# Filler ahead of the wait for the solved rows, modulation columns first, clears and key products shared out, in a two-layer transformer block on eight cores

## Chip, cores and metric

One Trainium2 chip; the same program runs on all 8 cores, one batch element each, with nothing exchanged between them. The time is the device time in microseconds of the slowest core.

## What is computed

For each of the 8 elements (x: 512 tokens x 128 channels, c: 128 numbers):

```python
mod = (silu(c) @ wmod).reshape(8, 6, 1, 128)          # sa, ca, ga, sb, cb, gb
h = layernorm(x) * (1 + ca) + sa
x = x + ga * gated_delta_rule(h)                      # 16 heads of 8, l2-normed q and k
#   per step t: S = a*(S - b*(S k) k^T) + b*v k^T;  o = S q;  a, b = sigmoid(h @ Wg.T + bg), ...
h = layernorm(x) * (1 + cb) + sb
x = x + gb * block(h)      # rmsnorm, softmax attention (16 heads), router top 2 of 8 experts, shared expert
```

ga and gb are kept at least 0.25 from zero.

## The kernel before

The program is written by hand: each engine has its own instruction list and everything is ordered by semaphores. All of the change lies in the first layer, whose recurrence is turned into chunk algebra. The 512 tokens are 8 segments of 64 (L), each of 8 chunks (N) of 8 tokens (C). On the 128 partitions stand 8 segments x 16 heads ("lanes"). R = 16 is a row of value and key parts side by side.

**Start.** SyncE loads x, the projection weights and biases, then the rest; ScalarE's queue loads c and the first 256 columns of wmod (line 772), whose product with silu(c) (line 1357) gives shift and scale. TensorE runs filler multiplies (`keep_warm`, line 1349) before and after it: their result is never read. VectorE takes statistics and normalises four tiles (line 1024) once GpSimd has the roots (lines 616 to 621); TensorE transposes them (line 1362), ScalarE modulates them into hT (line 781).

**Projections, products.** TensorE makes gates (line 1387, through the helper line 1370), keys (1390), keys and values by token (1395) and queries (1397). For every chunk the products of all key pairs (kk) and query-key pairs (qk) at distance k = 0 to 7 are needed: 64 chunks x (8 - k) elements each, written along diagonals of 8x8 tables. VectorE makes kk (line 1043), GpSimd qk (line 649); TensorE sums them over a head (line 1370, `by_head`). The tables must be zero elsewhere, so both are cleared early (lines 629, 777, 1008, 1025). `lanes_of` (line 1403) turns keys, values and queries into lanes. VectorE builds decays dm and gm (lines 1033, 1034), inverse squared norms (`inverse_squared_norms`, lines 1045 to 1049), scaled write gates brk, the key rows (line 1056) and value rows (line 1065) of wz. GpSimd scales the mask bdm (line 648) at the place DECAY_MASK_AT of the qk loop.

**Solve and transfers.** VectorE solves a triangular system in place in wz (lines 1067 to 1073, 14 operations, signal s_wz) and makes transfer products tb for two halves of four chunks (line 1080), of which it adds two pairs (1085) and GpSimd three pairs of the other half (683). GpSimd, after kd, gdiag, gmq, dmq, qg and am (lines 651 to 664) and the constant `place` (667 to 672), makes eight output-factor products pp once s_wz is there (line 677). TensorE's list is: seven filler multiplies behind the wait for s_wz (lines 1439, 1440), transfers 0 (1441, 1453), output factors 0 (1463, 1465), transfers 1, output factors 1. Then VectorE scans chunk states (1094, 1096), GpSimd makes state products (698), and TensorE sums them (1492). Segment carries, the output projection and the second layer follow, all behind that.

A float32 multiply shows as two TensorE instructions. GpSimd's and VectorE's `link` makes the next operation wait for the one before.

## Time and profile before

| | us |
|---|---|
| three runs | 254.59, 255.28, 256.03 (median 255.28) |
| the profiled execution | 255.69 |
| its span (slowest core, core 2) | 253.9 |
| spans of the eight cores | 244.2 to 253.9 |

Busy shares of core 2: PE 83%, VectorE 68%, GpSimd 59%, ScalarE 45%. Shares are means over stages, so what bounds a stage is read from the chain that ended last and from the timelines of single engines. In those, a group that waited has its idle time and what ended it in brackets. The program's names differ a little from the tiles: "tb" also holds kk_prod, "amp" also qk_prod, and "rojections_then_products" the projections and later the output-factor products. Filler multiplies appear under line 1349 and `by_head` under line 1370.

### The profile page before, as it was taken

Reading aid. Unit: us, or ns where it says so; the run is one execution under the profiler, and the core shown is the slowest. Engines: PE = TensorE matmul, PEld = TensorE weight load, DVE = VectorE, ACT = ScalarE, POOL = GpSimd, SP = SyncE. Lnnn points to the kernel's source line nnn. Section 1 sums busy time; section 2 is a strip of 40 time slices with the busy share of each in tenths; the row PEclk is TensorE's granted clock in tenths of the full one; section 3 lists DMA queues with packets and bytes.
Section 4 is the critical chain, followed back from the end, with each engine's and each line's share of the span. In section 5 each row is a group of like instructions: output and inputs, shape, how many; then the busy total and the mean of one; then the engine's idle time right before and its main releaser. Section 6 shows DMA issues by size and latency. Waiting matters only on the chain.

```text
span 253.9 us, 3983 instructions; the slowest of 8 cores (244.2 to 253.9 us)
## 1 busy us (share of the span) xinstructions
PE 211.6 (83%) x1368; PEld 139.9 (55%) x1377; DVE 172.6 (68%) x369; ACT 113.4 (45%) x221; POOL 150.6 (59%) x236
## 2 busy tenths in 40 slices
PE   7789827999999976987637999999989739789994
PEld 6656603445764566843213444444545629689982
DVE  6786799949783626053854788778895285983991
ACT  2554320010100016143633788788789357564761
POOL 4918889976563499220041767677586253463992
PEclk9979995999999998587995999999999967979999
DMA  6200000000000000040680221012220610006101
GB/s 125 64 3 0 4 1 0 0 0 0 3 0 0 0 0 0 16 112 6 182 177 9 65 62 50 20 60 62 62 66 3 127 41 0 0 4 124 45 0 41
DMA packets 10307, 9.73 MB, mean 38 GB/s; under 512 B 1328, under 2 KB 8688, under 8 KB 10288
## 3 DMA queue, kind: packets, MB, share of 16 engines
q1 hardware_dynamic: 10000, 9.35, 15.2%
q8 instruction: 11, 0.18, 0.3%
q10 hardware_dynamic: 288, 0.13, 0.2%
q14 instruction: 8, 0.07, 0.1%
HBM read 8.02 MB, written 1.46 MB: 37 GB/s over the span
## 4 chain that ended last, share of the span: by engine, by line
PE 47%; DVE 20%; DMA 12%; POOL 7%; ACT 5%; issue 5%; SPq 1%; DVEq 0%; POOLq 0%; ACTq 0%
PE psum L1492 9%; POOL act_lo L745 5%; PE psum L1622 4%; PE psum L1453 4%; PE psum L1349 4%; DVE negm L1193 3%; PE psum L1636 3%; PE psum L1597 3%; PE psum L1463 3%; DMA ks<-score_rows 3%; DMA cb_first<-combine_rows 3%; DMA ex<-combine_rows 2%; DMA wmod_sb<-wmod 2%; DVE psum L1070 2%; DVE wz L1072 2%
## 5 line engine op out<-in xcount | busy, mean ns | idle before, releaser
L1193 DVE TENSOR_REDUCE negm<-psum 128x1 f32<-128x512 f32 x64 | 42.3, 689 | 14.3 <-PE psum L1597 11.7
L745 POOL TENSOR_TENSOR act_lo<-ks,act_hi 128x256 fp32r<-128x256 f32 x36 | 28.3, 808 | 20.2 <-ACT act_hi L950 20.1
L901 ACT ACTIVATE ex<-psum 128x1024 f32<-128x1024 f32 x32 | 32.4, 1021 | 11.5 <-PE psum L1622 11.3
L1597 PE MATMUL psum<-ks,qs 128*128 128x512 bf16 x56 | 22.0, 402 | 5.1 <-DMA ks<-score_rows 4.6
L1665 PE MATMUL psum<-h_hi,w_hi 128*128 128x256 f32 x72 | 22.0, 306 | 2.2 <-DVE ks L1295 2.1
L698 POOL TENSOR_TENSOR amp<-py,sh 128x1024 f32<-128x1024 f32 x6 | 15.0, 2512 | 12.9 <-PE psum L1492 5.0
L1492 PE MATMUL psum<-amp,ident 128*128 128x128 f32 (+1 forms) x64 | 22.6, 526 | 0.0
L950 ACT ACTIVATE act_hi<-ks 128x256 fp32r<-128x256 f32 x36 | 14.9, 415 | 16.3 <-DVE ks L1302 15.5
L1636 PE MATMUL psum<-ex,v_ext 128*32 128x256 f32 x256 | 20.9, 399 | 1.3 <-ACT ex L901 0.7
L1295 DVE TENSOR_TENSOR ks<-psum,ex 128x256 f32<-128x256 f32 x36 | 15.0, 418 | 9.1 <-ACT ex L939 8.9
L1666 PE MATMUL psum<-h_hi,w_lo 128*128 128x256 f32 x72 | 21.0, 292 | 0.0
L1667 PE MATMUL psum<-h_lo,w_hi 128*128 128x256 f32 x72 | 21.0, 292 | 0.0
L1622 PE MATMUL psum<-qs,ks 128*128 128x256 bf16 x128 | 20.4, 284 | 0.5 <-issue 0.2
L723 POOL CAST mpad<-negm 128x4 bf16<-128x4 f32 x16 | 3.2, 202 | 25.4 <-DVE negm L1193 25.4
L740 POOL TENSOR_TENSOR w_lo<-w_raw,w_hi 128x384 fp32r<-128x384 f32 x18 | 17.9, 999 | 0.5 <-ACT w_hi L916 0.5
L1492 PEld LDWEIGHTS psum<-amp,ident 128*128 128x128 f32 x64 | 13.2, 207 | 8.4 <-issue 7.6
L1665 PEld LDWEIGHTS psum<-h_hi,w_hi 128*128 128x128 f32 x72 | 14.6, 202 | 3.4 <-issue 2.5
L1622 PEld LDWEIGHTS psum<-qs,ks 128*128 128x128 bf16 x128 | 12.8, 102 | 5.6 <-issue 1.1
L734 POOL TENSOR_TENSOR qs<-mrows,qs 128x256 bf16<-128x256 bf16 x16 | 10.8, 678 | 7.4 <-ACT mrows L894 7.2
L939 ACT ACTIVATE ex<-psum 128x256 f32<-128x256 f32 x36 | 13.4, 374 | 3.3 <-PE psum L1667 3.2
L1666 PEld LDWEIGHTS psum<-h_hi,w_lo 128*128 128x128 f32 x72 | 14.5, 201 | 0.0
L1667 PEld LDWEIGHTS psum<-h_lo,w_hi 128*128 128x128 f32 x72 | 14.4, 200 | 0.0
(289 smaller groups left out, 492.5 us busy)
## 6 DMA issues: line engine op xcount, KB each, us to landing
w_raw<-w_experts SPq DMA_DIRECT2D x9, 384.0 KB, 3.4
cb_first<-combine_rows SPq DMA_DIRECT2D x8, 128.0 KB, 6.3
ex<-combine_rows SPq DMA_DIRECT2D x8, 128.0 KB, 6.1
score_rows<-parts SPq DMA_DIRECT2D x2, 288.0 KB, 3.2
qs<-score_rows SPq DMA_DIRECT2D x2, 288.0 KB, 5.4
ks<-score_rows SPq DMA_DIRECT2D x2, 288.0 KB, 6.8
score_rows<-parts SPq DMA_DIRECT2D x2, 192.0 KB, 2.9
x_tok<-x SPq DMA_DIRECT2D x1, 256.0 KB, 3.5
```

Source lines behind the costliest of these rows:

```text
L698: pool.tensor_tensor(oprod[:, n % NO], py[:, n, :, DH:R].unsqueeze(2).broadcast_to([P, C, R, DH]), sh[:, n].unsqueeze(1).broadcast_to([P, ...
L740: pool.tensor_tensor(w_lo[:, e, piece], w_raw[:, e % 2, piece], w_hi[:, e, piece], ALU.subtract).then_inc(s_wlo, 1)
L745: pool.tensor_tensor(act_lo[:, u % NA, :], hid[:, u % NH, :], act_hi[:, u % NA, :], ALU.subtract).then_inc(s_alo, 1)
L901: act.activation(ex[:, n % NX], psum[:, 3 + 2 * (n % 2):5 + 2 * (n % 2), :], ACT.Exp, scale=SCALE).then_inc(s_ex, 1)
L1193: dve.tensor_reduce(negm[:, w % 2, i // 2, i % 2:i % 2 + 1], ring_bank(u), AX, ALU.max, negate=True).then_inc(s_rel_dve, 1)
L1492: last = pe.matmul(dst, ident[:, :], src[:, :, :, k], start=False, stop=(k == DH - 1), skip_group_check=True)
L1597: pe.matmul(dst, qs[:, p, tt * P:(tt + 1) * P], ks[:, g, p, :], start=True, stop=True).then_inc(s_ring, 1)
L1622: last = pe.matmul(bank(3 + 2 * (n % 2) + i)[:, half_of(g)], ks[:, g, p, kt * P:(kt + 1) * P], qs[:, p, half_of(h)], start=True, stop=True ...
L1636: last = pe.matmul(bank(7)[at:at + 32, 0:HT], v_ext[:, 2 * j + i, 2 * p + g, :], ex[:, n % NX, i, half_of(g)], start=first, stop=final, ti ...
L1665: pe.matmul(dst, w_hi[:, e, columns], rhs_hi, start=start, stop=False, skip_group_check=True)
L1666: pe.matmul(dst, w_lo[:, e, columns], rhs_hi, start=False, stop=False, skip_group_check=True)
L1667: return pe.matmul(dst, w_hi[:, e, columns], rhs_lo, start=False, stop=stop, skip_group_check=True)
```

## The change

- SyncE waits for x before it issues its further loads. ScalarE's queue issues the modulation columns ahead of c.
- kk_prod: ScalarE clears its second quarter at the start, ahead of the silu, and the second half as before; VectorE clears the first quarter after the statistics; the clear of a quarter ahead of gates goes. qk_prod: GpSimd clears a quarter while it waits for the statistics and the rest once all four tiles are normalised.
- kk and qk products run over chunks innermost (step 8 elements in, 64 out) instead of over tokens. GpSimd makes kk at distances 5 to 7, ahead of its clears of gdiag and sprod and the copy rep; VectorE makes 1 to 4.
- GpSimd makes bgm as well as bdm, one query product earlier (DECAY_MASK_AT 1); VectorE waits for it and brings the sign in with the key rows.
- VectorE takes the queries' inverse norms after the value rows instead of before the mask. ScalarE copies k_l as soon as the key rows are made.
- TensorE's seven filler multiplies no longer wait for s_wz. What stands between them and transfers 0 is a wait for the value rows (s_prep at 4).

The diff, cut to the changed lines and their neighbours:

```diff
--- before.py
+++ after.py
@@ -47,7 +47,8 @@
...
     WARM_NORM = 4
-    DECAY_MASK_AT = 2
+    DECAY_MASK_AT = 1
+    KK_DVE = 5
     NO = 4
@@ -149,16 +150,17 @@
...
         s_q_out = sem("token_queries_out")
-        s_zero_act = sem("key_products_zeroed_act")
+        s_zeroed = sem("key_products_zeroed")
         s_sq = sem("squares")
...
         s_kk = sem("key_products")
+        s_kk_pool = sem("key_products_pool")
         s_kks = sem("key_products_summed")
...
         s_norm = sem("inverse_norms")
-        s_decay = sem("decays_then_scaled_write_gates")
+        s_prep = sem("decays_then_write_gates_then_key_rows_then_value_rows")
         s_kl = sem("k_lanes_out")
@@ -520,6 +522,7 @@
...
             sp.dma_start(x_tok[:, :, :], x.rearrange("(t p) d -> p t d", p=P)).then_inc(s_x, 16)
+            sp.wait_ge(s_x, 16)
             sp.dma_start(w_in_sb[:, :], w_in).then_inc(s_win, 16)
@@ -620,13 +623,23 @@
...
+            pool.memset(qk_prod[:, 0:NC_ALL // 4], 0.0).then_inc(s_pch, 1)
+            done[0] += 1
             root(s_var, NT, mv[:, :, 1], 0, rstd[:, :], s_rstd)
...
                                  w_in_sb[:, 3 * D:3 * D + 2 * H].rearrange("p (c h) -> p c h", c=2)).then_inc(s_wg, 1)
-            link(pool.memset(qk_prod, 0.0))
+            pool.wait_ge(s_xn, NT)
+            link(pool.memset(qk_prod[:, NC_ALL // 4:], 0.0))
+            k_c, q_c = (t.rearrange("p (c i) -> p i c", i=C) for t in (k_sb, q_sb))
+            kk_e, qk_e = (t.rearrange("p c e -> p e c") for t in (kk_prod, qk_prod))
+            pool.wait_ge(s_zeroed, 3)
+            pool.wait_ge(s_ksb, 1)
+            for k in range(KK_DVE, C):
+                pool.tensor_tensor(kk_e[:, k * C:C * C:C + 1, :], k_c[:, 0:C - k, :], k_c[:, k:C, :], ALU.mult).then_inc(s_kk_pool, 1)
             link(pool.memset(gdiag[:, :, :, :], 0.0))
@@ -637,16 +650,15 @@
...
-            k_c, q_c = (t.rearrange("p (c i) -> p c i", i=C) for t in (k_sb, q_sb))
             n3 = "p d (n i) -> p n i d"
-            pool.wait_ge(s_ksb, 1)
             pool.wait_ge(s_qsb, 1)
...
-                    pool.wait_ge(s_decay, 2)
+                    pool.wait_ge(s_prep, 2)
+                    pool.tensor_tensor(bgm[:, :, :], gm[:, :, :], rows_of(brk), ALU.mult).then_inc(s_mask_k, 1)
                     pool.tensor_tensor(bdm[:, :, :, :], dm[:, :, :, :], rows_of(brk).unsqueeze(3).broadcast_to([P, N, C, C]), ALU.mult).then_inc(s_mask_k, 1)
-                pool.tensor_tensor(qk_prod[:, :, k * C:C * C:C + 1], q_c[:, :, k:C], k_c[:, :, 0:C - k], ALU.mult).then_inc(s_amp, 1)
+                pool.tensor_tensor(qk_e[:, k * C:C * C:C + 1, :], q_c[:, k:C, :], k_c[:, 0:C - k, :], ALU.mult).then_inc(s_amp, 1)
@@ -768,14 +780,19 @@
...
         def _(act):
+            act.dma_start(wmod_sb[:, 0:2 * D], wmod[:, 0:2 * D]).then_inc(s_c, 16)
             act.dma_start(c_col[:, :], c).then_inc(s_c, 16)
-            act.dma_start(wmod_sb[:, 0:2 * D], wmod[:, 0:2 * D]).then_inc(s_c, 16)
+            def zero_keys(first, end):
+                act.activation(kk_prod[:, first:end].rearrange("p (r c) e -> p r (c e)", c=2),
+                               ident[:, :].unsqueeze(1).broadcast_to([P, (end - first) // 2, P]), ACT.Copy, scale=0.0).then_inc(s_zeroed, 1)
+            act.wait_ge(s_ident, 1)
+            zero_keys(NC_ALL // 4, NC_ALL // 2)
             act.wait_ge(s_c, 32)
...
             act.activation(pause[:, :], c_col[:, :], ACT.Sigmoid)
-            act.wait_ge(s_ident, 1)
-            act.activation(kk_prod[:, NC_ALL // 2:].rearrange("p (r c) e -> p r (c e)", c=2),
-                           ident[:, :].unsqueeze(1).broadcast_to([P, NC_ALL // 4, P]), ACT.Copy, scale=0.0).then_inc(s_zero_act, 1)
+            zero_keys(NC_ALL // 2, NC_ALL)
             act.wait_ge(s_cols, 1)
@@ -797,12 +814,12 @@
...
             act.activation(rnorm[:, 0, :], ss[:, 0, :], ACT.Sqrt).then_inc(s_norm, 1)
+            act.wait_ge(s_prep, 3)
+            act.activation(k_l[:, :, :].rearrange("p d t -> p (d t)"), bank(3), ACT.Copy).then_inc(s_kl, 1)
             act.wait_ge(s_proj, QTOK_DONE)
...
             act.activation(rnorm[:, 1, :], ss[:, 1, :], ACT.Sqrt).then_inc(s_norm, 1)
-            act.activation(k_l[:, :, :].rearrange("p d t -> p (d t)"), bank(3), ACT.Copy).then_inc(s_kl, 1)
             act.wait_ge(s_lanes, 3)
@@ -1005,8 +1022,6 @@
...
             link(dve.tensor_tensor(gather[:, :, :, :], quarters[0], quarters[1], ALU.add))
-            link(dve.memset(kk_prod[:, 0:NC_ALL // 4], 0.0))
@@ -1014,6 +1029,8 @@
...
                 dve.bn_aggr(mv[:, tt, :], st6[:, tt, :]).then_inc(s_var, 1)
+            dve.memset(kk_prod[:, 0:NC_ALL // 4], 0.0).then_inc(s_zeroed, 1)
@@ -1022,7 +1039,6 @@
...
                 dve.tensor_scalar(xn[:, tt, :], x_tok[:, tt, :], mv[:, tt, 0:1], rstd[:, tt:tt + 1], ALU.subtract, ALU.mult).then_inc(s_xn, 1)
-            link(dve.memset(kk_prod[:, NC_ALL // 4:NC_ALL // 2], 0.0))
             dve.tensor_copy(c_wide[:, :], c_silu[:, 0:1].broadcast_to([P, P])).then_inc(s_wide, 1)
@@ -1032,15 +1048,16 @@
...
             link(dve.tensor_tensor(gm[:, :, :], dm[:, :, :, 0], a[:, :, 0:1].broadcast_to([P, N, C]), ALU.mult))
-            dve.sem_inc(s_decay, 1)
-            dve.wait_ge(s_zero_act, 1)
+            dve.sem_inc(s_prep, 1)
+            dve.wait_ge(s_zeroed, 3)
             dve.wait_ge(s_ksb, 1)
-            k_c = k_sb.rearrange("p (c i) -> p c i", i=C)
-            k_raw = bank(4).rearrange("p (c i) -> p c i", i=C)
-            for k in range(1, C):
-                dve.tensor_tensor(kk_prod[:, :, k * C:C * C:C + 1], k_raw[:, :, 0:C - k], k_c[:, :, k:C], ALU.mult).then_inc(s_kk, 1)
+            k_c = k_sb.rearrange("p (c i) -> p i c", i=C)
+            k_raw = bank(4).rearrange("p (c i) -> p i c", i=C)
+            kk_e = kk_prod.rearrange("p c e -> p e c")
+            for k in range(1, KK_DVE):
+                dve.tensor_tensor(kk_e[:, k * C:C * C:C + 1, :], k_raw[:, 0:C - k, :], k_c[:, k:C, :], ALU.mult).then_inc(s_kk, 1)
@@ -1050,13 +1067,13 @@
...
             link(dve.tensor_tensor(brk[:, 0, :], gl[:, 1, :], ss[:, 0, :], ALU.mult))
-            dve.sem_inc(s_decay, 1)
-            link(dve.scalar_tensor_tensor(bgm[:, :, :], gm[:, :, :], -1.0, brk[:, 0, :].rearrange("p (n i) -> p n i", i=C), ALU.mult, ALU.mult))
+            dve.sem_inc(s_prep, 1)
+            dve.wait_ge(s_mask_k, 1)
             dve.wait_ge(s_lanes, 1)
-            link(dve.tensor_tensor(wz[:, :, :, DH:R], bank(3).rearrange("p (d n i) -> p n i d", d=DH, i=C),
-                                   bgm[:, :, :].unsqueeze(3).broadcast_to([P, N, C, DH]), ALU.mult))
-            inverse_squared_norms(1)
-            dve.wait_ge(s_mask_k, 1)
+            link(dve.scalar_tensor_tensor(wz[:, :, :, DH:R], bank(3).rearrange("p (d n i) -> p n i d", d=DH, i=C), -1.0,
+                                          bgm[:, :, :].unsqueeze(3).broadcast_to([P, N, C, DH]), ALU.mult, ALU.mult))
+            dve.sem_inc(s_prep, 1)
+            dve.wait_ge(s_mask_k, 2)
             dve.wait_ge(s_kks, 1)
@@ -1064,6 +1081,8 @@
...
                                    brk[:, 1, :].rearrange("p (n i) -> p n i", i=C).unsqueeze(3).broadcast_to([P, N, C, DH]), ALU.mult))
+            dve.sem_inc(s_prep, 1)
+            inverse_squared_norms(1)
             for j in range(C - 1):
@@ -1408,7 +1427,8 @@
...
             lanes_of(3, k_tok)
-            pe.wait_ge(s_kk, C - 1)
+            pe.wait_ge(s_kk, KK_DVE - 1)
+            pe.wait_ge(s_kk_pool, C - KK_DVE)
             by_head(bank(6), lambda par: head_sel[:, par, :], lambda s: chunks_of(kk_prod, s)).then_inc(s_kks, 1)
@@ -1435,9 +1455,10 @@
...
                 if f == 0:
-                    pe.wait_ge(s_wz, 1)
                     keep_warm(WARM_TRANSFERS, bank(1), gdiag[:, 0:HALF].rearrange("p n k r -> p (n k r)"))
+                if f == 0:
+                    pe.wait_ge(s_prep, 4)
                 pe.matmul(bank(f), ident[:, :], gdiag[:, f * HALF:(f + 1) * HALF].rearrange("p n k r -> p (n k r)"), start=True, stop=False)
...
                 if f == 0:
```

## Rows read from the trace of the kernel before

**Rows 1.** The chain that ended last (core 2): start us, us, what.

```profile
1.28 5.08 DMA wmod_sb<-wmod
...
58.88 0.86 PE psum L1441 x2
...
69.06 11.13 PE psum L1492 x32
...
91.72 1.58 PE psum L1503 x14
```

**Rows 2.** Timeline of TensorE: start us, us, engine, line, op; idle before <-releaser.

```profile
7.58 2.91 PE L1349 MATMUL psum<-ident 128*128 128x128 f32 x12
...
13.46 0.65 PE L1370 MATMUL psum<-hT,w_gates 128*32 128x64 f32 x32 [1.03 <-ACT hT L781]
...
39.38 9.06 PE L1349 MATMUL psum<-gdiag,ident 128*128 128x512 f32 x14 [6.15 <-DVEq L1073]
```

**Rows 3.** Stretches of 2 us (core 2).

```profile
core 2: us, PE busy (x) PEld busy (x) DVE busy (x) ACT busy (x) POOL busy (x), PEclk, DMA share, GB/s
...
16.00:18.00 2.00, 2.00 (x7) 1.55 (x6) 1.68 (x6) 1.52 (x3) 0.00 (x0) 0.56 0.00 0
...
40.00:42.00 2.00, 2.00 (x3) 0.67 (x2) 2.00 (x5) 0.00 (x0) 2.00 (x2) 0.50 0.00 0
```

**Rows 4.** Timeline of VectorE, to 47 us.

```profile
8.03 3.97 DVE L1024 TENSOR_SCALAR xn<-x_tok,mv,rstd 128x128 f32<-128x128 f32 x4
...
17.02 3.41 DVE L1043 TENSOR_TENSOR tb<-psum,rojections_then_products 128x448 f32<-128x448 f32 x7 [0.21 <-DVE gm L1034]
...
29.06 1.09 DVE L1070 TENSOR_TENSOR psum<-wz,psum 128x896 f32<-128x896 f32 x1
...
39.33 4.87 DVE L1080 TENSOR_TENSOR tb<-wz,psum 128x512 f32<-128x512 f32 x8
44.12 2.78 DVE L1085 TENSOR_TENSOR tb<-tb 128x512 f32<-128x512 f32 x2
```

**Rows 5.** DMA issues of the page: KB each, us from issue to landing.

```profile
x_tok<-x SPq DMA_DIRECT2D x1, 256.0 KB, 3.5
```

**Rows 6.** Timeline of ScalarE, to 17 us.

```profile
8.01 1.89 ACT L777 ACTIVATE tb<-ident 128x2048 f32<-128x2048 f32 x1
...
15.89 0.60 ACT L787 ACTIVATE rojections_then_products<-psum 128x512 f32<-128x512 f32 x1 [1.15 <-PE psum L1390]
```

**Rows 7.** Timeline of GpSimd, to 67 us.

```profile
7.31 3.51 POOL L629 MEMSET amp<- 128x4096 f32 x1
...
20.23 2.42 POOL L649 TENSOR_TENSOR amp<-rojections_then_products 128x512 f32<-128x512 f32 x2 [6.28 <-ACT rojections_then_products L794]
...
23.64 4.00 POOL L649 TENSOR_TENSOR amp<-rojections_then_products 128x384 f32<-128x384 f32 x6
28.60 1.38 POOL L652 TENSOR_TENSOR kd<-k_l,dm 128x512 f32<-128x512 f32 x1 [0.97 <-ACT k_l L805]
...
30.51 1.08 POOL L659 TENSOR_TENSOR dmq<-dm,rnorm 128x512 f32<-128x512 f32 x1
...
33.97 1.27 POOL L664 TENSOR_TENSOR am<-am,dmq 128x512 f32<-128x512 f32 x1 [0.94 <-ACT am L814]
...
39.32 10.34 POOL L677 TENSOR_TENSOR rojections_then_products<-wz,am 128x1024 f32<-128x1024 f32 x8 [0.60 <-DVEq L1073]
49.63 3.72 POOL L683 TENSOR_TENSOR tb<-tb 128x512 f32<-128x512 f32 x3
...
59.65 6.93 POOL L698 TENSOR_TENSOR amp<-py,sh 128x1024 f32<-128x1024 f32 x3 [3.82 <-issue]
```

**Rows 8.** Groups by form, GpSimd to 70 us, then VectorE from 100 us.

```profile
L649 POOL TENSOR_TENSOR amp<-rojections_then_products 128x512 f32<-128x512 f32 x1 | 1.3, 1297 | 6.3 <-ACT rojections_then_products L794 6.3
...
L649 POOL TENSOR_TENSOR amp<-rojections_then_products 128x64 f32<-128x64 f32 x1 | 0.4, 419 | 0.0
...
L658 POOL TENSOR_TENSOR gmq<-gm,rnorm 128x64 f32<-128x64 f32 x1 | 0.3, 320 | 0.0
...
L1158 DVE TENSOR_SCALAR xr<-xf,rstd_f 128x128 f32<-128x128 f32 x4 | 0.9, 282 | 2.1 <-POOL rstd_f L621 2.1
```

## The prediction

> **What bounds the kernel now.** The chain that ended last comes first. From 39.38 us TensorE is that chain without a break until its output sums end at 91.72 us [rows 1]. TensorE's timeline shows what opens it: seven filler multiplies (14 instructions, 9.06 us) whose result nobody reads, after a pause of 6.15 us; they wait for the solved rows [rows 2]. The stretches show that the granted clock was then at 0.50 (half level, 1.2 GHz), which is why 14 instructions take so long [rows 3]. Ahead of 39.38 us stands VectorE's solve, from 29.06 us, and ahead of that TensorE's products and the four normalisations from 8.03 us, 3.97 us for 4 x 128 elements [rows 4]. What follows 70 us hangs on this chain.
>
> **Part 1, columns and normalisation.** Now the columns land at 6.36 us [rows 1], behind SyncE's traffic. They go first, and SyncE issues its second load only after x has landed. x took 3.5 us, the columns 5.1 us; issued at 0.81 us they land between 4.3 and 5.9 us [rows 1, 5]. ScalarE's new early clear is half of one of 1.89 us [rows 6]; with table loads it is through by some 5.7 us. Both hide under the opening filler, which ends near 6.3 us, so the column products start 0.4 us earlier and the second filler, which ended at 10.49 us, ends at 10.06 us [rows 2]. The normalisations took 1 us each beside GpSimd's clears (7.31 to 13.95 us), though the same form costs 282 ns in a later stage [rows 4, 7, 8]. The long clear now waits for them. From 7.65 us, 4 x 0.28 us, they end at 8.8 us. **The second filler is then in front**: four transposes behind it take 0.9 us, modulation 1.0 us, and the gate products start at 12.0 us instead of 13.46 us [rows 2]. So the gain is 1.5 us and not the 3 us that VectorE alone would give. SyncE's wait makes the projection weights and biases late: issued by 4.9 us, they are there by 10.0 us even at the columns' 5.1 us, and 12.0 us is when they are read. Bounds for this part: 1.2 to 1.8 us. The granted clock was 0.56 from 16 to 18 us, after pauses that now mostly vanish [rows 3]; keeping it at 1.00 would save 0.9 us in this stretch and as much in the one before. I book nothing for it, since what stands behind it is GpSimd.
>
> **Part 2, products and order of small steps.** VectorE keeps four of its seven key products and reads them in another order of elements; it cannot need much more than the 3.41 us of all seven, which started at 17.02 us [rows 4]. Starting 1.5 us earlier they end by 19 us, long before the mask (23.5 us, below) that their sums are multiplied with.
> GpSimd gets the other three and the scaled decays (0.3 us). More important, clearing gdiag and sprod and copying rep (10.8 to 13.95 us, then in idle time) now stand behind those products [rows 7]. Ends that no row shows, here and below, are the next start less the idle time in its bracket: 20.23 - 6.28 = 13.95.
> The price of the new order on GpSimd is not in the trace. With 512 elements, one contiguous and one repeated operand take 1.08 us, two contiguous ones 1.27 us, and a repeated one with one that steps 64 elements 1.38 us: 0.59 ns per element for a strided stream, 1.17 ns for two [rows 7]. The last query product, 64 elements, has the new steps already and took 419 ns, against 320 ns for 64 contiguous ones: 1.55 ns [rows 8]. The ends are 0 (two contiguous operands cost what query product 0 costs, 1297 ns) and 2.3 ns, twice my value; I take 1.17 ns, because it comes from long instructions, as most of these are. On 384 key and 2304 query elements that is 0.45 and 2.7 us. The Trainium skill speaks against this edit too (GPSIMD Engine Reference, Performance pitfalls for Q7 kernels): reads that step over more than 8 bytes take about 2.9 cycles per element instead of 1.9. Its estimate would be 2.2 us in all, and a time 0.9 us below mine.
> GpSimd, step by step. The keys are ready at 16.5 - 1.5 = 15.0 us (the end of ScalarE's copy) [rows 6]. Key products of 192, 128 and 64 elements, by a line through 1297 ns for 512 and 419 ns for 64: 0.67 + 0.54 + 0.42, plus 0.45, 2.1 us -> 17.1. Clears and copy 3.1 -> 20.2. Query product 0, 1.3 + 0.6 -> 22.1. Decays 0.3 and mask 1.1 -> 23.5 us.
> VectorE behind it: mask times products, write gates, value rows (0.70, 0.23, 0.69 us, the 1.7 us ahead of 29.06 us) -> 25.2; then the query norms, 0.85 us, which stood earlier and now stand in front of the solve -> 26.0 us. The solve takes its 10.2 us: 26.0 to 36.2 us, 3.0 us earlier [rows 4]. A VectorE operation with two SBUF inputs may still wait for a running GpSimd one, up to 1.8 us for the write gates; that too would hide behind GpSimd below. Nobody but the solve waits behind the norms.
>
> **Part 3, the filler.** It now needs only the decay diagonal and the queries. GpSimd: 23.5 us, query products 1 to 7 (2.42 + 4.00 - 1.30 = 5.1, plus 2.1) -> 30.7; kd to qg, 28.60 to 33.03 us before, 4.4 -> 35.1; am 1.3 -> 36.4; place 3.4 (to 38.72 us before) -> 39.8 us [rows 7, 8]. TensorE sums the query products from 30.7 to 32.6 us, then fills: at full clock 0.43 us a pass, as line 1441's two took 0.86 us, so 14 are 6.0 -> 38.6 us; at the old pace 9.06 -> 41.7 us. Both lie beside the solve and the transfer products. Transfers 0 then end with VectorE: 36.3 + 4.87 + 2.78 = 43.9, plus 0.86 = 44.8 us [rows 1, 2, 4]. **GpSimd is late next**: its output-factor products cannot start at 36.2 us, as the solve would let them, but at 39.8 us (39.32 before); with 10.34 us they end at 50.1 us [rows 7]. TensorE has by then consumed all but the last and is done at 50.9 us, where it was at 58.88 us: 8.0 us earlier. GpSimd's pair sums (3.7 us) end at 53.8 us, before their turn. From there TensorE has the same 10.2 us to the output sums (61.1 for 69.06 us) and their 22.7 us [rows 1]. GpSimd's clears (2.5 us) let its state products start at 56.4 instead of 59.65 us at 2.31 us each [rows 7]: the third is ready at 63.3 us, and TensorE wants it about 3.7 us after 61.1 us. It stays covered by 1.5 us.
> The wait for value rows that stands where the solve's stood is over by 25.2 us and costs nothing.
>
> **Sum.** 8.0 us off everything after 69 us. The profiled execution took 255.69 us (span 253.9 and 1.8 around it), 0.4 us over the median; it would take 247.7 us, and the median 255.28 - 8.0 = 247.3 us. Without the strided price GpSimd starts at 36.7 us, VectorE and TensorE bound transfers 0, and the gain is 10.6 us; at twice the price it is 4.8 us.
>
> **Rivals.**
> A, the forecast: GpSimd's strided products set the output factors. For it: 1.38 against 1.08 us, and 419 ns for 64 elements. 247.3 us (246.4 with the page's price, 248.3 with product 7's). Chance 0.54.
> B, strides cost GpSimd nothing: 244.7 us, a little less if the clock holds at 14 to 18 us. For it: the old order already writes with a step of nine elements and costs what contiguous rows cost. Chance 0.25.
> C, strides cost twice my value: 250.4 us. Chance 0.12.
> D, the other side: filler that ends before the solved rows come warms the wrong stretch. TensorE then waits for VectorE and GpSimd between 39 and 50 us (some 6 us in all), the granted clock falls as it did after the pause of 6.15 us and stays low while work arrives piecemeal. Some 20 us of full-clock work lie between filler and output sums; all of it at half clock, less the 6 us that are waits anyway, adds 14 us: 261 us. It decides from 8 us added. Against it: no single pause would exceed 3 us. Chance 0.04.
> E, it does not do what it says: the clears still collide, and later stages wait for something else. 255 us. Chance 0.05, a fifth of it with a gain that shows.
>
> **How the numbers follow.** A measurement here can tell about 0.5%, 1.3 us. Faster by more: A, B, C and a fifth of E, 0.92; same 0.04; slower 0.04. The range, 244.0 to 250.8 us, takes in A, B and C with the bounds of part 1 and leaves out D, E and the outer ends of B and C.
>
> **What would show it.** Normalisations near 0.28 us each and gates near 12 us; the solve near 26 us; query products over 8 us in total on GpSimd (under B 6.5 us); filler from about 32.6 us, some 6 us long; the first output factors ended by GpSimd's last product near 50 us; granted clock 1.00 from 40 to 60 us. A low clock there, or output sums that wait for state products, would make it wrong.

## The result and the profile after

The changed kernel takes 247.83 us in the median of four runs (246.63 to 249.68), beside 254.94 us for the kernel before (253.15 to 256.03): a ratio of 0.966, interval 0.960 to 0.973. Predicted were 247.3 us. A fifth execution took 244.84 us. In some executions the granted clock of two or more cores sits at 0.81 instead of 1.00 for most of the span, so a ratio here rests only on executions whose two dies agree (all cores at 0.81 agree too) and that are within 1.5% of the fastest (two of these five, 246.84 and 246.63 us), and single readings below come from cores at 1.00 unless they say otherwise.

The profiled execution took 246.84 us. Spans of its cores, mean granted TensorE clock:

```profile
core 0: 244.8 us, clock 0.932
...
core 2: 242.1 us, clock 0.943
...
core 6: 236.2 us, clock 0.954
```

Core 0 is the slowest, and it is not like the others. The starts of four stages, from the timelines of all cores:

| us | gate products | solve | output factors 0 | output sums |
|---|---|---|---|---|
| before, all cores | 13.4 to 14.2 | 28.9 to 30.9 | 54.0 to 56.4 | 68.6 to 71.0 |
| after, cores 1 to 7 | 9.8 to 10.6 | 25.3 to 26.0 | 45.0 to 45.7 | 59.6 to 61.4 |
| after, core 0 | 9.9 | 25.3 | 51.3 | 65.9 |

At the output sums that is 9.3 us earlier on core 2 (59.56 for 68.90), 9.6 on core 3, but 5.2 on core 0 (65.86 for 71.01). From there to the end of the span the cores need 179.6 us in the mean before and 179.2 after (175 to 185 by core), so what was won ahead of the output sums is kept.

TensorE's timeline, core 0:

```profile
6.78 1.59 PE L1368 MATMUL psum<-ident 128*128 128x128 f32 x12
...
9.86 0.65 PE L1389 MATMUL psum<-hT,w_gates 128*32 128x64 f32 x32 [1.02 <-ACT hT L798]
...
30.70 6.28 PE L1368 MATMUL psum<-gdiag,ident 128*128 128x512 f32 x14
...
47.74 3.67 PE L1474 MATMUL psum<-tb,ident 128*128 128x512 f32 x4 [6.47 <-DVE tb L1104]
51.25 4.11 PE L1484 MATMUL psum<-rojections_then_products,ident 128*128 128x512 f32 x16
```

Against [rows 2]: the second filler takes 1.59 us where it took 2.91, the gates start 3.6 us earlier, and the seven filler passes run while the solve does, in 6.28 us and with no idle time ahead of them. What had been 6.15 us of pause and 9.06 us of filler on the chain is gone. In its place core 0 has a wait of 6.47 us for VectorE's pair sums. VectorE, core 0:

```profile
7.34 1.12 DVE L1041 TENSOR_SCALAR xn<-x_tok,mv,rstd 128x128 f32<-128x128 f32 x4
...
18.39 1.29 DVE L1069 TENSOR_TENSOR brk<-gl,ss 128x64 f32<-128x64 f32 x1
...
21.94 1.13 DVE L1080 TENSOR_TENSOR brk<-gl,rnorm 128x64 f32<-128x64 f32 x1
...
25.30 1.10 DVE L1089 TENSOR_TENSOR psum<-wz,psum 128x896 f32<-128x896 f32 x1 [0.55 <-DVE ss L1065]
...
35.56 4.87 DVE L1099 TENSOR_TENSOR tb<-wz,psum 128x512 f32<-128x512 f32 x8
40.35 7.93 DVE L1104 TENSOR_TENSOR tb<-tb 128x512 f32<-128x512 f32 x2
```

and core 2, which stands for the rest:

```profile
40.32 3.61 DVE L1104 TENSOR_TENSOR tb<-tb 128x512 f32<-128x512 f32 x2
```

The same two additions of two SBUF operands take 3.61 us there and 7.93 us on core 0 (2.78 us before [rows 4]). One line's instructions, duration in ns as min/median/max, core 0:

```profile
L1104 DVE TENSOR_TENSOR tb<-tb x2: 677/4003/7329, 40.4 to 47.6; 128x512 f32<-128x512 f32 x2
```

and core 2:

```profile
L1104 DVE TENSOR_TENSOR tb<-tb x2: 1650/1846/2041, 40.3 to 41.9; 128x512 f32<-128x512 f32 x2
```

One addition took 7.33 us and the other 0.68. What ran beside them is in GpSimd's timeline, core 0:

```profile
8.51 2.67 POOL L635 MEMSET amp<- 128x3072 f32 x1 [0.51 <-DVE xn L1041]
...
12.38 1.90 POOL L642 TENSOR_TENSOR tb<-rojections_then_products 128x192 f32<-128x192 f32 x3 [1.20 <-ACT rojections_then_products L804]
...
17.46 2.15 POOL L661 TENSOR_TENSOR amp<-rojections_then_products 128x512 f32<-128x512 f32 x1 [0.18 <-POOL rep L646]
...
21.13 7.66 POOL L661 TENSOR_TENSOR amp<-rojections_then_products 128x448 f32<-128x448 f32 x7
...
37.70 9.43 POOL L689 TENSOR_TENSOR rojections_then_products<-wz,am 128x1024 f32<-128x1024 f32 x8
```

The eight output-factor products run without a gap from 37.70 to 47.13 us, and the long addition ends at 47.7 us: it waited for the last of them, although all but the first two began after it. On cores 1 to 7 the same products take 10.33 to 10.35 us, 0.9 us more: there the two engines took turns. The Trainium skill (SBUF — State Buffer, Who interferes with whom) says that a VectorE instruction with two SBUF inputs contends with a GpSimd instruction that reads SBUF, and that the shared pair of ports is an exclusive lock. The trace agrees on cores 1 to 7, where no addition took longer than one of GpSimd's products and itself together; on core 0 the loser lost to a row of instructions, 7.3 us, not to one. What decides between the two is not shown: GpSimd's row began 2.65 us ahead of the additions on core 0 and 2.66 us on core 2.

TensorE was through with what it had at 41.3 us, and its clock goes too. Stretches of 2 us, core 0:

```profile
core 0: us, PE busy (x) PEld busy (x) DVE busy (x) ACT busy (x) POOL busy (x), PEclk, DMA share, GB/s
...
42.00:44.00 2.00, 0.00 (x0) 0.00 (x0) 2.00 (x1) 0.00 (x0) 2.00 (x2) 1.00 0.00 0
44.00:46.00 2.00, 0.00 (x0) 0.00 (x0) 2.00 (x1) 0.00 (x0) 2.00 (x3) 0.59 0.00 0
46.00:48.00 2.00, 0.26 (x1) 0.26 (x2) 2.00 (x2) 0.00 (x0) 1.14 (x3) 0.50 0.00 0
```

In the pause the granted clock falls to 0.50 (1.2 GHz), and the four instructions behind it take 3.67 us. On the other cores it stays high: in 30 to 60 us it is 1.00 on cores 2, 3, 6 and 7 and 0.94 to 0.95 on 1, 4 and 5 (0.83 to 0.89 before on all). Cores 4 and 5 lose it between 44 and 48 us, behind the two short waits for the pair sums that cores 2, 3 and 6 have as well, and start their output sums at 61.3 and 61.4 us for it, 1.7 and 1.9 us after core 2.

The chain that ended last (core 0) is then VectorE, not TensorE, from 35.56 us:

```profile
35.56 4.87 DVE tb L1099 x8
40.44 7.26 DVE tb L1104
...
66.02 11.13 PE psum L1513 x32
...
88.68 1.58 PE psum L1524 x14
```

From the output sums on nothing has changed: 22.66 us to the last of these rows, as in [rows 1] (91.72 - 69.06).

### The profile page after: what moved, and what is told of

Same layout as the page of the kernel before. It is cut to its first block, busy times and chain, and to the rows that moved or that the text cites. A ratio compares the mean times of both kernels' runs of the same rounds, so it can differ in the third digit from the quotient of the medians.

```text
span 244.8 us, 3987 instructions; the slowest of 8 cores (236.2 to 244.8 us)
## 1 busy us (share of the span) xinstructions
PE 204.8 (84%) x1368; PEld 135.7 (55%) x1377; DVE 175.4 (72%) x364; ACT 116.0 (47%) x223; POOL 155.5 (64%) x241
## 4 chain that ended last, share of the span: by engine, by line
PE 44%; DVE 27%; ACT 9%; POOL 9%; issue 5%; DMA 4%; ACTq 0%; SPq 0%; DVEq 0%; POOLq 0%
PE psum L1513 9%; POOL act_lo L757 6%; PE psum L1643 5%; PE psum L1657 4%; PE psum L1618 3%; DVE negm L1212 3%; PE psum L1474 3%; PE psum L1484 3%; DMA ks<-score_rows 3%; DVE tb L1104 3%; PE psum L1686 2%; DVE psum L1089 2%; DVE wz L1091 2%; DVE tb L1099 2%; PE psum L1688 2%
## 5 line engine op out<-in xcount | busy, mean ns | idle before, releaser
L757 POOL TENSOR_TENSOR act_lo<-ks,act_hi 128x256 fp32r<-128x256 f32 x36 | 28.8, 823 | 14.9 <-ACT act_hi L967 14.9
L1474 PE MATMUL psum<-tb,ident 128*128 128x512 f32 x22 | 11.7, 680 | 6.5 <-DVE tb L1104 6.5
L956 ACT ACTIVATE ex<-psum 128x256 f32<-128x256 f32 x36 | 13.4, 374 | 3.7 <-PE psum L1688 3.7
```

The costliest lines, as they stand in the source:

```text
L757: pool.tensor_tensor(act_lo[:, u % NA, :], hid[:, u % NH, :], act_hi[:, u % NA, :], ALU.subtract).then_inc(s_alo, 1)
L1474: last = pe.matmul(bank(f), ident[:, :], tb[:, f, i].rearrange("p n k r -> p (n k r)"), start=False, stop=(i == terms[-1]))
```

## Experiments

Labels say what differs; each edit is against the kernel before or the changed one, as named. None leaves out computed work: the filler's results are never read. "Marks" are the starts in the table above.

**1. The filler alone.** The kernel before, with the filler moved and nothing else.

```diff
-                    pe.wait_ge(s_wz, 1)
                     keep_warm(WARM_TRANSFERS, bank(1), ...)
+                    pe.wait_ge(s_wz, 1)
```

> The kernel before with one edit: the seven filler multiplies stand ahead of TensorE's wait for the solved rows. Theory (TensorE's filler was the path): solve still starts at 29.1 us, filler runs from 33.2 us, transfers 0 end with VectorE's pair sums at about 47.8 us instead of 54.45 us, and all after it is about 6.5 us earlier: ratio near 0.975 to the kernel before. Rival (the front and the sharing out give the gain, the filler is hidden anyway): output factors 0 start within 1 us of where they did, ratio 0.995 or more. Rival (filler warms the wrong stretch): granted clock low from 42 to 55 us and a ratio of 1.0 or above.

Measured: 247.29 us (245.71 to 249.19) against 254.67, ratio 0.969 (0.962 to 0.976). TensorE's timeline, core 2:

```profile
33.25 6.28 PE L1349 MATMUL psum<-gdiag,ident 128*128 128x512 f32 x14
...
45.33 1.12 PE L1453 MATMUL psum<-tb,ident 128*128 128x512 f32 x2 [1.37 <-DVE tb L1085]
47.06 1.13 PE L1453 MATMUL psum<-tb,ident 128*128 128x512 f32 x2 [0.61 <-DVE tb L1085]
48.02 4.10 PE L1463 MATMUL psum<-rojections_then_products,ident 128*128 128x512 f32 x16
```

Output factors start at 48.02 us instead of 54.29, the output sums at 62.63 instead of 68.9: 6.3 us from one line. The clock over 40 to 50 us is 1.00 on all cores, and the pauses for the pair sums add to 2.0 us, so rival D, a filler that warms the wrong stretch, falls here. In time the one line (247.29 us) gives all that the whole change gives (247.83 us).

**2. Everything but the filler.** The changed kernel, the old wait ahead of the filler.

```diff
                 if f == 0:
+                    pe.wait_ge(s_wz, 1)
                     keep_warm(WARM_TRANSFERS, ...)
```

> The changed kernel with its filler put back behind the wait for the solved rows. Theory (the two parts add): gates at 9.8 us and solve at 25.3 us as in the changed kernel, filler from 35.5 us at the low clock for part of it, output factors 0 at about 50.5 us, all after it 3.5 to 4 us earlier than before: ratio near 0.985. Rival (the front's gain is spent in GpSimd's later queue): ratio 0.995 or more.

Measured: 259.33 us (258.14 to 259.83), with cores 4 and 5 at a mean clock of 0.83, so no ratio can be formed. On cores 0 to 3 the marks are 10.1 to 10.3, 25.6 to 26.0, 49.7 to 51.2 and 64.3 to 65.8 us: gates and solve as in the changed kernel, output sums 2.8 to 6.7 us earlier than on the same cores before, 4.4 us in the mean. The other parts are worth that much by themselves at this mark, and the filler's 6.3 us is not in it. What they give to the whole time can't be read from it: all six executions lost clock on two or four cores, and all were slower than the kernel before beside them (254.67 us).

**3. The old order of elements on GpSimd.** The changed kernel; only GpSimd's products go back to tokens innermost.

```diff
-            k_c, q_c = (t.rearrange("p (c i) -> p i c", i=C) for t in (k_sb, q_sb))
+            k_c, q_c = (t.rearrange("p (c i) -> p c i", i=C) for t in (k_sb, q_sb))
...
-                pool.tensor_tensor(qk_e[:, k * C:C * C:C + 1, :], q_c[:, k:C, :], k_c[:, 0:C - k, :], ALU.mult).then_inc(s_amp, 1)
+                pool.tensor_tensor(qk_prod[:, :, k * C:C * C:C + 1], q_c[:, :, k:C], k_c[:, :, 0:C - k], ALU.mult).then_inc(s_amp, 1)
```

> The changed kernel, but GpSimd's key and query products run over tokens innermost again, as before (VectorE's stay chunk innermost). Theory of the prediction (strides on GpSimd set the output factors): query products take 6.5 us instead of 9.8 us, GpSimd starts its output-factor products at about 35.5 us instead of 37.7 us, and the output sums start 1.5 to 2 us earlier. Rival (TensorE and VectorE are the path at transfers 0, GpSimd has slack): transfers 0 end within 0.5 us of 45.0 us, the output sums start within 0.5 us of 59.6 us, ratio to the kernel before as for the changed one, 0.966.

Measured: 254.96 us (252.96 to 256.98) at low clocks, so again no ratio; the marks speak. Groups by form (GpSimd, core 0) of the changed kernel:

```profile
L661 POOL TENSOR_TENSOR amp<-rojections_then_products 128x512 f32<-128x512 f32 x1 | 2.1, 2147 | 0.2 <-POOL rep L646 0.2
...
L661 POOL TENSOR_TENSOR amp<-rojections_then_products 128x256 f32<-128x256 f32 x1 | 1.1, 1143 | 0.0
...
L661 POOL TENSOR_TENSOR amp<-rojections_then_products 128x64 f32<-128x64 f32 x1 | 0.4, 433 | 0.0
```

and of this one:

```profile
L660 POOL TENSOR_TENSOR amp<-rojections_then_products 128x512 f32<-128x512 f32 x1 | 1.3, 1293 | 0.2 <-POOL rep L645 0.2
...
L660 POOL TENSOR_TENSOR amp<-rojections_then_products 128x256 f32<-128x256 f32 x1 | 0.7, 743 | 0.0
...
L660 POOL TENSOR_TENSOR amp<-rojections_then_products 128x64 f32<-128x64 f32 x1 | 0.4, 434 | 0.0
```

The new order costs 0.85 us on 512 elements (1.67 ns each), 0.40 on 256, nothing on 64, where one token per chunk is left and both orders take the same steps. The Trainium skill (GPSIMD Engine Reference, Performance pitfalls for Q7 kernels) has 2.9 cycles in place of 1.9 for wide reads, 50% more; on 512 elements it is 66% here. With the old order the solve starts at 23.5 to 24.0 us (25.3) and GpSimd's output factors at 34.0 to 34.4 us (37.7) on cores 0 to 5. The price of the strides reaches the solve as waits of VectorE. In the kernel before, core 2, the first write gates met only the end of query product 0:

```profile
21.25 0.35 DVE L1052 TENSOR_TENSOR brk<-gl,ss 128x64 f32<-128x64 f32 x1
```

In the changed kernel this operation (L1069 above) takes 1.29 us and ends at 19.7 us, as query product 0 does (19.6 us), and the second write gates (L1080) take 1.13 us beside product 1; with the shorter products of the old order the two take 0.42 and 0.44 us. On cores 1, 3 and 5 the gain reaches TensorE: output factors 0 at 42.6 to 43.0 us, output sums at 57.2 to 57.6, 2.0 to 2.4 us earlier than the changed kernel's 59.6. On cores 0, 2 and 4 it doesn't (62.1 to 63.1 us); TensorE's timeline, core 0:

```profile
44.34 3.78 PE L1473 MATMUL psum<-tb,ident 128*128 128x512 f32 x4 [4.89 <-DVE tb L1103]
47.91 4.66 PE L1483 MATMUL psum<-rojections_then_products,ident 128*128 128x512 f32 x16
```

That is the shut-out pair sum again (5.36 us for one addition on core 0), in a kernel that differs only in the order of GpSimd's elements; cores 6 and 7, at a clock of 0.81, have it too. A gain in GpSimd's queue can be given back in full by it.

**4. No pair sums in the first half.** The changed kernel; TensorE adds the four products itself.

```diff
-    PAIRED0 = 2
+    PAIRED0 = 0
```

> The changed kernel with PAIRED0 = 0: VectorE adds no pairs of transfer products of the first half, TensorE takes eight single ones. Theory (VectorE's additions of two SBUF tiles wait for GpSimd's running products, 3.6 us on most cores and 7.9 us on core 0, where TensorE then stood idle for 6.5 us): transfers 0 end at 44.6 us on every core, no core starts its output sums later than 60.5 us, and the time falls by 2 to 4 us against the changed kernel, ratio near 0.955 to the kernel before. Rival (core 0's wait is made good later or another core is as slow for another reason): same time as the changed kernel within 1 us. Rival (two more multiplies on TensorE cost their 1.7 us): 1 to 2 us slower.

Measured: one execution at full clock, the profiled one, 241.99 us; three others 254.96 to 256.89, so no ratio. With no additions in the first half there is nothing to shut out: the output sums start between 59.1 and 61.5 us on all eight cores, where the changed kernel has 59.6 to 65.9, and the spans end at 240.0 us instead of 244.8. GpSimd's products take 9.4 us everywhere. The typical core gains next to nothing (59.1 for 59.6 us) and the latest gains 4.4 us, which is what the metric counts.

**5. The long clear early.** The changed kernel, without GpSimd's wait for the normalised tiles.

```diff
-            pool.wait_ge(s_xn, NT)
             link(pool.memset(qk_prod[:, NC_ALL // 4:], 0.0))
```

> The changed kernel, but GpSimd clears the other three quarters of the query-product table without waiting for the normalised tiles. Theory (the normalisation waits for a running GpSimd clear): the clear runs from about 8.0 to 10.7 us, a normalisation that meets it lasts until it ends, gates start near 12 us instead of 9.8 us where the clear starts ahead of the normalisations, and the solve some 1 to 2 us later. Rival (TensorE's second filler is in front, as the prediction had it): gates within 0.3 us of 9.8 us.

Measured: 254.73 us (247.52 to 256.70), 247.52 in the profiled one. VectorE's timeline, core 0:

```profile
7.65 3.40 DVE L1040 TENSOR_SCALAR xn<-x_tok,mv,rstd 128x128 f32<-128x128 f32 x4
```

beside GpSimd's, same core:

```profile
8.01 2.65 POOL L634 MEMSET amp<- 128x3072 f32 x1
```

The normalisations take 3.40 us again instead of 1.12, and the gates start at 12.1 to 12.6 us instead of 9.8. The clear's move is worth 2.3 of the 3.7 us at the front, both in the mean of the eight cores; no run shows which other part gave the rest. The output sums start at 62.0 to 64.3 us.

**6. The old order of loads.** The changed kernel, c ahead of the columns and no wait of SyncE for x.

```diff
-            sp.wait_ge(s_x, 16)
...
-            act.dma_start(wmod_sb[:, 0:2 * D], wmod[:, 0:2 * D]).then_inc(s_c, 16)
             act.dma_start(c_col[:, :], c).then_inc(s_c, 16)
+            act.dma_start(wmod_sb[:, 0:2 * D], wmod[:, 0:2 * D]).then_inc(s_c, 16)
```

> The changed kernel with the old order of loads: c ahead of the columns, and SyncE's further loads issued without a wait for x. Theory: columns land at 6.3 us instead of about 4.3 us, their products start at 6.7 us instead of 6.1 us, gates at about 10.4 us instead of 9.8 us, all after it 0.5 us later. Rival (the order of loads is what took 3.6 us off the front): gates at 12 us or later. Rival (the loads are hidden behind the opening filler): gates within 0.2 us of 9.8 us.

Measured: 253.95 us (250.36 to 254.50), no ratio. Gates at 9.7 to 10.5 us on six cores (9.8 to 10.6 in the changed kernel), 10.9 and 12.0 us on the other two; the column products start at 6.06 us on core 0 in both. The load order is worth at most 0.4 us on a typical core; that it evens out two late cores is possible, but one execution doesn't show it.

**7 and 8. No filler at all**, in the changed kernel and in the kernel before.

```diff
-    WARM_TRANSFERS = 7
+    WARM_TRANSFERS = 0
```

> The changed kernel with no filler ahead of transfers 0 (WARM_TRANSFERS = 0). It asks what the filler is worth now that it stands in idle time. Theory (filler now costs nothing and keeps the clock): TensorE pauses from 32.6 us to the first transfer product near 36 us, the granted clock falls to half for a stretch between 36 and 45 us, transfers 0 still end with VectorE's second pair sum near 44 to 45 us, but output factors 0 run partly at half clock, so the output sums start 0 to 3 us later than at 59.6 us. Rival (filler is of no use at all now): output sums start at 59.6 us or earlier, clock 1.00 throughout.

Measured in the changed kernel: 254.74 us (254.07 to 255.10), no ratio. Stretches of core 0 (columns as above):

```profile
38.00:40.00 2.00, 2.00 (x4) 0.74 (x3) 2.00 (x5) 0.00 (x0) 2.00 (x4) 0.50 0.00 0
40.00:42.00 2.00, 2.00 (x5) 0.76 (x3) 2.00 (x3) 0.00 (x0) 2.00 (x2) 0.75 0.00 0
42.00:44.00 2.00, 1.47 (x3) 0.30 (x2) 2.00 (x2) 0.00 (x0) 2.00 (x2) 1.00 0.00 0
```

The granted clock does fall, to 0.50 from 38 to 40 us, but it is back at 1.00 from 42 us, while TensorE still waits for the pair sums. The output sums start at 59.5 to 60.2 us on cores 0 to 3, against 59.6: where it now stands the filler gives nothing.

> The kernel before with no filler ahead of transfers 0 (WARM_TRANSFERS = 0). Theory (the gain of the filler's move is only that nine microseconds of useless multiplies leave the path; where they go does not matter): solve from 29.1 us, first transfer product near 40 us at half clock, transfers 0 end with VectorE's pair sums near 47.8 us or, where the clock is late, up to 1.5 us after; output sums from 62.5 to 64 us (62.6 us with the filler moved), ratio 0.969 to 0.975. Rival (filler in the idle time is what keeps the clock and so is worth something): output sums from 66 us or later, ratio above 0.98.

Measured in the kernel before: 250.67 us (247.88 to 254.00), ratio 0.978 (0.969 to 0.987), which rests on the two faster executions. TensorE's timeline, core 2:

```profile
39.87 2.05 PE L1441 MATMUL psum<-gdiag,ident 128*128 128x512 f32 x2 [6.17 <-DVEq L1073]
41.71 7.12 PE L1453 MATMUL psum<-tb,ident 128*128 128x512 f32 x12
```

The transfers run partly at half clock (0.73 in the mean from 40 to 50 us), and still the output sums start at 62.6 to 64.6 us on seven cores, nearly where moving the filler put them (62.6 on core 2). On core 4 the pair sums took from 46.2 to 52.9 us and the output sums started at 70.4: the shut-out happens in the old kernel's order too. So the gain of the filler's move is that 9 us of it left the chain, hardly that it fills: in the mean the output sums start 0.2 us later without it than in experiment 1 (63.5 us without core 4, for 63.3). Whether the ratios, 0.978 and 0.969, differ is not shown; their intervals overlap.

**9. Old order and no pair sums together**, against the changed kernel.

> The changed kernel with both of the edits that helped its front: GpSimd's products over tokens innermost, and no pair sums on VectorE. Theory (strides delay the solve by 1.7 us and GpSimd's products by 3.7 us; pair sums are what waits for GpSimd): solve from 23.5 us, output-factor products from 34 us on all cores, transfers 0 end at 42.6 us, no core above 43.5 us, output sums from 57.2 us against 59.6 us (and 65.9 us on the late core) of the changed kernel, time 3 to 5 us below the changed kernel in undisturbed runs. Rival: with the pair sums gone the filler (7 multiplies, to 35 us, then a diagonal and eight products) is in front, and nothing is won over the edit without pair sums: 59 us.

Measured: 254.95 us (253.76 to 256.10), cores 4 to 7 at a mean clock of 0.84, no ratio. On cores 0 to 3 the solve starts at 23.5 to 23.9 us and the output sums at 57.0 to 59.0, 0.6 to 2.6 us earlier than the changed kernel's 59.6 and with no core shut out; on cores 0 and 2 GpSimd began its output factors only at 35.6 and 36.0 us. On cores 4 to 7 they start at 64.6 to 65.9.

**10 to 12. The same again on another chip**, to get intervals: the changed kernel, experiment 4's, and experiment 9's with four filler passes instead of seven.

> The changed kernel once more, beside the others. Theory (a VectorE pair sum that loses the race against GpSimd's chain of products makes one core late by 5 to 6 us, on some cores of some executions): transfers 0 end at 45.0 us on most cores, and a core on which the pair sums last over 7 us starts its output sums at about 66 us. Rival (core 0's late start in the first profile was a single event): all cores start their output sums between 59.5 and 61.5 us. Ratio near 0.966 either way.

> The changed kernel with PAIRED0 = 0 once more, with more rounds. Theory: no core starts its output sums later than 61.6 us, undisturbed runs near 242 us, ratio to the kernel before about 0.95. Rival: no faster than the changed kernel beside it.

> PAIRED0 = 0, GpSimd's products over tokens innermost, and four filler multiplies instead of seven. Theory (with pair sums gone the filler stands in front of transfers 0 again: it ended at 34.8 us where the first product was there at 34.4 us): filler ends near 32.3 us, transfers 0 end near 41.5 us where GpSimd let the filler start at 28.6 us, output sums from 56 to 57 us; GpSimd's last output-factor product at 43.4 us then bounds output factors 0. Rival (the clock falls in the pause between filler and first product): output sums from 57.5 us or later.

| | us | before there | ratio |
|---|---|---|---|
| changed kernel | 254.56 (253.28 to 258.66) | 254.37 | 1.002 (0.998 to 1.006) |
| experiment 4's | 255.93 (254.79 to 257.90) | 254.37 | 1.007 (1.002 to 1.012) |
| rows, no pair sums, four passes | 252.75 (252.33 to 255.18) | 254.37 | 0.996 (0.992 to 1.000) |

None of the three shows the gain; 0.966 and 0.95 had been expected of the first two. Without pair sums the profiled execution, with all cores at 0.81, starts its output sums at 65.8 to 66.7 us, some 2 us after the 63.7 to 64.0 us of five of the changed kernel's six cores at that level: there experiment 4's edit costs time. The changed kernel there, spans and mean clocks:

```profile
core 0: 250.5 us, clock 0.841
...
core 4: 241.8 us, clock 0.929
core 5: 243.9 us, clock 0.937
...
core 7: 252.7 us, clock 0.835
```

and its stretches, core 0, then core 4:

```profile
core 0: us, PE busy (x) PEld busy (x) DVE busy (x) ACT busy (x) POOL busy (x), PEclk, DMA share, GB/s
20.00:40.00 20.00, 18.48 (x127) 10.33 (x126) 17.99 (x28) 3.91 (x8) 19.72 (x30) 0.81 0.01 2
...
140.00:160.00 20.00, 19.98 (x159) 8.88 (x158) 14.71 (x25) 14.31 (x20) 12.22 (x31) 0.81 0.14 40
...
core 4: us, PE busy (x) PEld busy (x) DVE busy (x) ACT busy (x) POOL busy (x), PEclk, DMA share, GB/s
20.00:40.00 20.00, 17.59 (x126) 9.89 (x125) 18.03 (x28) 3.91 (x8) 19.72 (x30) 1.00 0.01 2
60.00:80.00 20.00, 20.00 (x61) 11.63 (x60) 14.04 (x22) 1.19 (x2) 9.43 (x5) 1.00 0.00 0
```

The gates and the solve start as in the first comparison (9.8 to 10.5 and 25.2 to 26.2 us). From 20 us on, cores 0 to 3, 6 and 7 are granted 0.81, and their output sums start at 63.7 to 69.1 us; the 69.1 us are core 7's, whose pair sums took 8.00 us, so the shut-out was no single event. Cores 4 and 5 never show 0.81, are back at 1.00 after each pause, and end at 241.8 and 243.9 us, within the spans of the first comparison. So the saved work is still saved, and six cores spend the saving at 0.81 of the clock.

This is not a matter of the chip alone. Counting the executions of the whole study in which at least two cores had a mean granted clock under 0.87:

| | of | with it |
|---|---|---|
| kernel before, on the three chips of the experiments | 43 | 3 |
| experiments 1 and 8 in it (filler moved, filler out) | 8 | 0 |
| changed kernel, first comparison | 5 | 1 |
| changed kernel, another chip | 13 | 13 |
| its nine variants (2 to 7, 9, 11, 12) | 57 | 55 |

The kernel before kept its clock in 28 of 29 executions on the very chip where the changed one lost it in 13 of 13. Moving the filler (experiment 1) doesn't bring the loss, and neither putting it back (2) nor leaving it out (7) takes it away; nor does undoing the load order (6). It goes with the other edits, and the front is the likeliest place, but no run isolates it. One difference in the traces is a hint and no more: from 14 to 20 us the granted clock of the kernel before is 0.50 to 0.74 on all eight cores, that of the changed kernel 1.00 on all in the first comparison. In the profile of experiment 10 the six cores stand at 1.00 until 14 us, at 0.87 to 0.92 from 14 to 16 us and at 0.81 from 16 us. Against it: experiment 5 has a late front again, with 0.50 to 0.60 from 14 to 16 us on seven cores of its profiled execution, which kept its clock, and two of its three executions lost it all the same.

The Trainium skill (TensorE: Matmul & The Clock Gate, Seeing it yourself) has a third level of 13/16, 0.81, for a whole die when three of its cores run dense multiplies. The number agrees; that cores 4 and 5 of experiment 10 never showed it beside 6 and 7 does not.

## Why the prediction came out, step by step

**The main line held.** The filler was what stood on the chain, it left it, and from the output sums on everything moved with them (179.6 us before, 179.2 after): 7.1 us in the median against 8.0 predicted. At the output sums experiment 1 gives 6.3 us to the filler; experiment 2 gives some 4 to the rest.

**Front: a mis-sized term, and "the second filler is then in front" was wrong.** 1.5 us was booked, 3.6 measured (core 0 against core 2; 3.7 in the mean of the cores). The normalisations shortened as said (1.12 us for four, 0.28 each) and the clear was the cause (experiment 5). But the second filler took 1.59 us, not the 2.91 of [rows 2] that the step kept, so it wasn't in front. The trace of before had the sign: on six of its eight cores this filler took 1.58 us. The hiding of the loads held (experiment 6).

**Price of the strides: too low per element, too high for short products.** 3.15 us were booked on 2,688 elements. Measured against the old order: 2.57 us on query products 1 to 7, 0.85 on the first, 0.37 on the key products, 3.8 us in all, 1.4 ns per element; between the value taken and twice it, and nearer the former. It did not tell where the prediction had it: experiment 3 shows it at the solve, 1.7 us, as waits of VectorE, and not as output factors that wait for GpSimd's row.

**Solve at 26.0: measured 25.3.** The gates came 2.2 us earlier than forecast, and the mask's end with them (21.2 for 23.5 us). Ahead of it the first write gates had waited as well (1.29 us instead of 0.35). Behind it VectorE's product for the value rows' write gates, 64 elements, took 1.13 us instead of 0.23, beside a running GpSimd product, and the query norms with the wait behind them 1.4 instead of 0.85. The wait of the value rows' write gates was named ("up to 1.8 us") but was held to hide behind GpSimd; it stood ahead of the solve.

**"GpSimd is late next": wrong on which engine.** It began its output factors at 37.7 us, not 39.8, and ended at 48.0. On typical cores output factors 0 start at 44.96 us (44.8 predicted), behind VectorE's transfer products and pair sums, and TensorE then has no gap worth the name, as in rival B's picture: rival A's time came, and not A's reason for it. So the typical core gained 9.3 us where 8.0 were forecast.

**The pair sums: missed.** 2.78 us was carried over from [rows 4]. They took 3.6 us on most cores and 7.93 on one, which turned that core's 9 us into 5.2 and made it the slowest of the profiled execution; core 1 of the kernel before already had 3.67. The sum of 8.0 us came out near 7.1 because a front that was better than thought and a core that was shut out cancelled. That is luck. Experiment 4 gives a measure of its size, 242.0 us without the pair sums, in a single execution.

**Rival D** had the right resource in a wrong place. Behind the early filler five cores keep full clock from 40 to 60 us, two fall to half from 44 to 48 us at a cost of 1.7 to 1.9 us, core 0 falls in its long wait, and with no filler at all (experiments 7 and 8) the output sums start within a microsecond or two of where they start with it.

**What was not forecast at all** is the clock level of 0.81. Of the signs named, "granted clock 1.00 from 40 to 60 us" held on five cores (0.91 on 4 and 5, 0.83 on core 0); what full clock on eight cores at once may bring was not weighed. The forecast time holds where 1.00 is granted; on the chip of experiments 10 to 12 the ratio is 1.002.

## What to carry over

Ask of warming work first whether it stands on the chain: here one moved line (experiment 1, ratio 0.969) brought as much as the whole change (0.966), and kept its clock in all four executions. When an engine's work moves forward in time, list which VectorE instructions with two SBUF operands it now runs beside, and read every core, since the slowest decides and such a wait can be as long as the other engine's whole row. Read the granted clock of all cores, and compare on more than one chip, before a ratio is believed.

## What was not expected of the hardware

- A VectorE addition with two SBUF operands took 7.33 us (7.40 in a second profile), kept out by GpSimd products in a row (0.42 to 2.03 us each), on one core of eight in each of the two profiles of the changed kernel, one of eight in experiment 8's profile of the kernel before without filler, and on five in experiment 3 (5.36 us on core 0), while on the other cores the engines took turns (1.65 and 2.04 us).
- The same GpSimd product of 512 elements takes 2147 ns with strides of 8 in and 64 out, and 1293 with tokens innermost; of 64 elements 433 and 434.
- Two cores of a die whose granted clock returns to 1.00 beside two that never go above 0.81 between 20 and 160 us (means 0.91 and 0.94 beside 0.77 and 0.76), and a change of the program that moved the level of 0.81 from 1 in 29 executions to 13 in 13 on the same chip (1 in 5 in the first comparison).
